# Narrow attention: scores per head in column groups, query zeros by DMA, all copies of turned probabilities on ACT

## The chip, the cores and the metric

The kernel runs on one core of a Trainium2 chip. A core has five engines, each with its own instruction queue that is worked off in order: TensorE (PE, matrix products; its weight loads are shown as PEld), VectorE (DVE), ScalarE (ACT), GpSimd (POOL) and SyncE (SP, which issues the DMA transfers here). They wait for each other by semaphores alone. The metric is the device time of one execution in microseconds (us).

## The reference

The whole is a two-layer perceiver on x of 32 sequences x 32 tokens x 512 numbers (1024 tokens). Each of the six sublayers is added to x after a layer norm:

```python
x = x + _L0_xattn_ref(_layernorm(x, axis=-1), ctx_512, ...)   # wide cross attention
x = x + _L0_attn_ref(_layernorm(x, axis=-1), ...)             # narrow self attention: "sa"
x = x + _L0_ffn_ref(_layernorm(x, axis=-1), ...)              # "f0"
x = x + _L1_xattn_ref(_layernorm(x, axis=-1), ctx_512, ...)   # narrow cross attention: "xa"
x = x + _L1_attn_ref(_layernorm(x, axis=-1), ...)             # wide self attention: "wa"
x = x + _L1_ffn_ref(_layernorm(x, axis=-1), ...)              # "f1"
```

The change touches sa and xa. Both have 16 heads of 32 numbers, 32 queries and 32 keys per sequence and head. The core of sa, which is like that of xa but for the mask and the biases:

```python
scores = jnp.einsum('bsnh,btnh->bnst', k, q) / math.sqrt(HEAD_SIZE)
scores = jnp.triu(scores) + -10000.0 * jnp.tril(ones, k=-1)
attn = jax.nn.softmax(scores, axis=2)
out = jnp.einsum('bnkq,bnkh->bqnh', attn, v)
return out.reshape(b, s, NUM_HEADS * HEAD_SIZE) @ Wo + bo
```

## The kernel before

Tokens lie in NT = 8 tiles of 128, four sequences of 32 tokens each (BPT = 4); the 512 columns in DC = 4 chunks of 128, four heads of 32 each (GH = 4). X holds the residual stream. Each sublayer is a function with blocks of its own; a block holds one instruction stream per engine, and the next block starts on every engine when all have ended the one before.

`narrow_attention` runs two blocks. The first is `narrow_projections`. DVE normalizes the eight tiles (`ln_vector`: small instructions on 128x8 numbers at lines 182 to 195, among them L184, then one L201 a tile), PE turns each tile (L256), ACT copies it out (L265) and DVE forms a low-order remainder (L222), since large products are made of three products with high and low parts (`split_product`, L138 to L140). After the fifth copy ACT splits the first two weight chunks (L1269; DVE the low part, L1313). In xa, PE makes a key product with the raw latents (L1223) after each turned tile. Then PE makes the query chunks (and in sa the key chunks and values). ACT copies the queries (L1299, L1301) into `qd`, a view of the buffer BIG with the axes chunk, sequence and 128 columns. `qd` is block-diagonal: head h of a chunk has its 32 numbers on partitions 32h to 32h+31 in columns 32h to 32h+31, and the rest is zero. POOL writes the zeros for each chunk at the block's start (L1211, four clears of 128x4096 numbers), and ACT's first copy of a chunk waits for its clear (`q_clear`).

The second block is `narrow_attend`. Per tile t:

- PE, score (L1387): for each of 4 sequences and 4 chunks one product, 128 columns of `qd` as weights, 32 keys moved. A product of float32 operands shows up as two loads and two multiplications, so a tile has 32 pairs in the trace.
- DVE, before the exponential: scale and mask (L1092; in sa L1097 too), maximum (L1099), subtract (L1101). ACT: exponential (L1105). DVE, after it: sum, reciprocal, multiply (L1110 to L1114).
- PE, turn (L1122): four transposes of the probabilities.
- Spread: the turned probabilities go into the block-diagonal `probsT`, one copy per sequence of the tile: two on ACT (L1142), two on DVE (L1129). POOL clears `probsT` once (L1082).
- PE, value (L1398): per head a product of 32 columns of v as weights and 128 columns of `probsT` moved, into the head's 32 output partitions; heads go round the four groups of 32 output columns.
- ACT copies the contexts (L1429), DVE forms their low part (L1443), PE makes the output product (L138 to L140, 12 products of 512 columns), DVE adds it to X (L1450) and takes statistics for the next norm (L170).

In sa POOL adds the output bias to X at the start of this block (L1377), and DVE's first L1450 waits for all eight adds.

The order is written out by `steps`: in round n, each part runs for tile n + ahead, in the order of the list. Before, the lists are

```python
PE:   (2, score), (0, value), (-1, output), (1, turn)
ACT:  (2, exp), (0, copy), (1, spread_scalar)
DVE:  (1, after_exp), (2, before_exp), (0, low), (-1, residual), (1, spread_vector)
```

`softmax_parts` is also used by the wide self attention (`wide_attend`), whose lists have no output part.

## Time and profile before

| | us |
|---|---|
| three runs | 1462.31, 1454.99, 1461.63 (median 1461.63) |
| profiled execution | 1460.48, its span 1458.7 |
| PE busy (share of the span) | 1247.9 (86%) |
| DVE busy | 976.6 (67%) |
| ACT busy | 687.6 (47%) |
| POOL busy | 451.9 (31%) |
| block of narrow_projections, sa | 532.4 to 627.4 |
| block of narrow_attend, sa | 627.4 to 720.9 |
| block of narrow_projections, xa | 902.4 to 961.7 |
| block of narrow_attend, xa | 961.7 to 1052.2 |

A share of busy time is a mean over stages with different limits. What a stage costs is read from its own timeline: which engine stands idle, what it waits for, and who waits for it. The granted clock of PE has two levels, 1.00 (2.4 GHz) and 0.50 (1.2 GHz); a window's figure is the mean of what was granted in it.

### The profile page before, as it was taken

The page shows a single profiled execution, that of the slowest core. Times are in us where ns is not written, and L with a number is a line of the kernel's source. Part 1 is how long each engine was busy: PE and PEld are TensorE (multiplying, and loading weights), DVE is VectorE, ACT ScalarE, POOL GpSimd, SP SyncE. Part 2 cuts the span into 40 slices and gives each one's busy share as a digit, 9 for nine tenths or more (in the row PEclk, how much of TensorE's full clock was granted, in tenths as well). Part 3 has the DMA queues.
Part 4 walks back from the last instruction along what each step waited for, and adds up shares of the span by engine and source line. Part 5 has one row for each costly group of instructions (what it writes and reads, how often), then busy time and mean ns, then how long its engine had stood idle before and what let it go on. Part 6 is the DMA issues. An engine that isn't in the chain of part 4 may idle for free. (4 is left out here: it accounts for less than half of the span.)

```text
span 1458.7 us, 17164 instructions
## 1 busy us (share of the span) xinstructions
PE 1247.9 (86%) x6258; PEld 938.0 (64%) x6274; DVE 976.6 (67%) x1567; ACT 687.6 (47%) x1198; POOL 451.9 (31%) x348
## 2 busy tenths in 40 slices
PE   5999998799999958999571265899699999899799
PEld 4666654588867846898430143578578887578555
DVE  6777786599974753358669996447676535567566
ACT  3565564688873517122165331632255513555273
POOL 1565555677830030040054762100035520000000
PEclk9999999899999988968886577877889997999899
DMA  4333431324323620010230001000111110046301
GB/s 165 126 119 118 131 103 40 82 70 123 83 71 118 245 94 0 1 37 1 72 137 0 0 1 58 1 30 1 37 47 48 44 31 14 0 173 245 116 1 58
DMA packets 64051, 103.69 MB, mean 71 GB/s; under 512 B 22400, under 2 KB 43232, under 8 KB 58848
## 3 DMA queue, kind: packets, MB, share of 16 engines
q1 hardware_dynamic: 63968, 102.59, 21.3%
q8 instruction: 51, 0.84, 0.2%
q14 instruction: 32, 0.26, 0.1%
HBM read 92.07 MB, written 10.50 MB: 70 GB/s over the span
## 5 line engine op out<-in xcount | busy, mean ns | idle before, releaser
L583 POOL TENSOR_TENSOR roped<-roped,turned 128x512 f32<-128x512 f32 x96 | 125.8, 1326 | 98.5 <-DVE turned L549 98.5
L1795 PE MATMUL PS<-ident,BIG 128*128 128x128 f32 x256 | 39.5, 321 | 72.9 <-DVE BIG L241 71.7
L256 PE MATMUL PS<-ident,HN 128*128 128x128 f32 x192 | 40.3, 355 | 69.8 <-DVE HN L201 49.6
L1795 PEld LDWEIGHTS PS<-ident,BIG 128*128 128x128 f32 x256 | 35.7, 167 | 78.2 <-issue 56.0
L256 PEld LDWEIGHTS PS<-ident,HN 128*128 128x128 f32 x192 | 29.9, 183 | 85.7 <-DVE HN L201 44.2
L549 DVE TENSOR_TENSOR roped<-PS,rope_q_sb 128x512 f32<-128x512 f32 x96 | 65.6, 683 | 16.6 <-ACT turned L489 12.6
L1211 POOL MEMSET BIG<- 128x4096 f32 x8 | 28.4, 3590 | 142.7 <-POOLq L860 110.1
L1873 ACT ACTIVATE f_hq<-PS,negm 128x512 bf16<-128x512 f32 x64 | 40.3, 690 | 67.8 <-PE PS L1795 67.7
L1782 PE MATMUL PS<-f_w,f_xq 128*128 128x512 bf16 x248 | 61.0, 400 | 10.2 <-ACT f_xq L267 9.4
L819 DVE TENSOR_REDUCE nmax<-PS 128x1 f32<-128x257 f32 x128 | 54.4, 425 | 20.9 <-PE PS L719 20.0
L1883 POOL TENSOR_TENSOR BIG<-BIG,f_b 128x2048 f32<-128x2048 f32 x8 | 37.6, 4735 | 99.0 <-DMA f_beta<-in_beta 98.4
L719 PE MATMUL PS<-kT,BIG 128*128 128x257 f32 x256 | 62.7, 389 | 2.5 <-ACT kT L783 2.5
L138 PE MATMUL PS<-wa_HT,wa_wqk 128*128 128x512 f32 x160 | 63.2, 395 | 1.6 <-DVE wa_HT_low L222 1.6
L768 ACT ACTIVATE PS<-PS,nmax 128x257 f32<-128x257 f32 x128 | 57.2, 447 | 12.8 <-DVE nmax L819 12.8
L139 PE MATMUL PS<-wa_HT_low,wa_wqk 128*128 128x512 f32 x160 | 62.8, 393 | 0.0
L140 PE MATMUL PS<-wa_HT,wa_wqk_low 128*128 128x512 f32 x160 | 62.8, 392 | 0.0
L1805 PE MATMUL PS<-f_w,f_hq 128*128 128x512 bf16 x248 | 59.2, 394 | 0.4
L1587 POOL TENSOR_TENSOR BIG<-BIG,wa_turned 128x512 f32<-128x512 f32 x32 | 46.7, 1458 | 39.6 <-DVE wa_turned L1609 39.6
L719 PEld LDWEIGHTS PS<-kT,BIG 128*128 128x128 f32 x256 | 49.3, 194 | 11.1 <-ACT kT L783 2.7
L952 PE MATMUL PS<-wa_out_w,wa_out_part 128*128 128x512 f32 x128 | 51.0, 398 | 5.8 <-DVE wa_out_part_low L989 5.4
L201 DVE TENSOR_SCALAR HN<-X,meanvar,rstd 128x512 f32<-128x512 f32 x48 | 38.0, 801 | 23.7 <-PE PS L256 23.5
L138 PE MATMUL PS<-HT,wq 128*128 128x512 f32 x128 | 52.2, 408 | 1.6 <-DVE HT_low L222 1.6
(279 smaller groups left out, 3746.6 us busy)
## 6 DMA issues: line engine op xcount, KB each, us to landing
raw<-in_ffw SPq DMA_DIRECT2D x16, 1024.0 KB, 4.9
xo_raw<-in_ffw SPq DMA_DIRECT2D x8, 1024.0 KB, 5.7
f_w<-ternary SPq DMA_DIRECT2D x4, 2048.0 KB, 10.6
wa_out_raw<-in_ffw SPq DMA_DIRECT2D x8, 1024.0 KB, 5.6
wa_raw<-in_wqk SPq DMA_DIRECT2D x20, 256.0 KB, 2.6
wq_raw<-in_wq SPq DMA_DIRECT2D x16, 256.0 KB, 2.6
kv<-in_ctx SPq DMA_DIRECT2D x32, 128.0 KB, 2.7
kt<-in_ctx SPq DMA_DIRECT2D x64, 64.0 KB, 2.6
```

What stands on the lines that cost most here:

```text
L138: pe.matmul(psum, w, x, start=(n == 0), stop=False)
L139: pe.matmul(psum, w, x_low, start=False, stop=False)
L140: ins = pe.matmul(psum, w_low, x, start=False, stop=(n == last))
L256: last = pe.transpose(PS[:, banks[t % 2], c * P:(c + 1) * P], HN[:, t % 2, c * P:(c + 1) * P], ident[:, :])
L549: return dve.tensor_tensor(by_batch(dst), by_batch(src), table(k, m), ALU.mult)
L583: added = pool.tensor_tensor(roped[:, h % 2, m, cols], roped[:, h % 2, m, cols], turned[:, m, cols], ALU.add)
L719: pe.matmul(PS[:, g, 0:L], by_batch[:, b, g * P:(g + 1) * P], kT[:, b % 2, 0:L], start=True, stop=True).then_inc(score_done, 1)
L768: act.activation(PS[:, g, 0:L], PS[:, g, 0:L], ACT.Exp, bias=nmax[:, b % 2, g:g + 1], accum_out=rsum[:, b % 2, g:g + 1]).then_inc(exp_done, 1)
L819: dve.tensor_reduce(nmax[:, b % 2, g:g + 1], PS[:, g, 0:L], AX_X, ALU.max, negate=True).then_inc(max_done, 1)
L1782: last = pe.matmul(up_banks(n)[:, f * 512:(f + 1) * 512], xq[:, d, t * P:(t + 1) * P], w1[:, d, at:at + 512], start=(d == 0), stop=(d == D ...
L1795: last = pe.transpose(PS[:, f, c * P:(c + 1) * P], hid[:, t, k * P:(k + 1) * P], ident[:, :])
L1805: last = pe.matmul(PS[:, DOWN_BANKS[t % 2], :], hq[:, t % 2, k, :], w2[:, k, :], start=(k == 0), stop=(k == FC - 1))
```

## The change

It has these parts:

- Scores: instead of one product with 128 weight columns per sequence and chunk, four products with 32 weight columns each, one per head, each into its own 32 output partitions. The contraction still runs over 128 partitions, so the zeros are still needed. The buffer's view is now called `q`.
- The zeros come by DMA: a new input `zeros` of 128x1024 numbers (512 KB) is loaded four times into each of four chunks, 16 transfers in all, issued by SP behind the block's own loads. ACT waits for the four transfers of a chunk.
- In sa the bias for X is loaded in the projections' block, and POOL adds it there, after the last of the eight normalizations, instead of in the attend block.
- In narrow attentions all four spread copies are on ACT (`shared` is False); wide attention keeps two and two.
- New lists: PE (0, value), (-1, output), (1, turn), (3, score); ACT (0, copy), (1, spread), (2, exp); DVE without the spread. `steps` starts one round earlier. ACT's split of the output weights moves from ahead of the copy of tile 0 to ahead of the exponential of tile 1.

```diff
     out["ident"] = np.eye(P, dtype=f32)
+    out["zeros"] = np.zeros((P, 1024), f32)
     return {k: np.ascontiguousarray(v.astype(f32)) for k, v in out.items()}
...
-        def softmax_parts(name, stack, scale, mask, multiply):
+        def softmax_parts(name, stack, scale, mask, multiply, shared):
...
                     pe.wait_ge(spread_a, t - 1)
-                    pe.wait_ge(spread_v, t - 1)
+                    if shared:
+                        pe.wait_ge(spread_v, t - 1)
                 for g in range(G):
...
                 before_spread(act, t)
-                spread(t, (0, 1), lambda o, i: act.activation(o, i, ACT.Copy)).then_inc(spread_a, 1)
+                spread(t, (0, 1) if shared else range(BPT), lambda o, i: act.activation(o, i, ACT.Copy)
+                       ).then_inc(spread_a, 1)
...
                 pe.wait_ge(spread_a, t + 1)
-                pe.wait_ge(spread_v, t + 1)
+                if shared:
+                    pe.wait_ge(spread_v, t + 1)
...
-            for n in range(-2, NT + 1):
+            for n in range(-3, NT + 1):
                 for ahead, part in parts:
...
-        def narrow_projections(name, use, cross, qd, kT, v):
+        def narrow_projections(name, use, cross, q, kT, v, bo, bias_done):
...
                 wv_high_done, wv_low_done = sem(name + "_wv_high"), sem(name + "_wv_low")
-                q_clear = sem(name + "_q_clear")
+                q_clear = [sem(f"{name}_q_clear{c}") for c in range(DC)]
+                bo_in = sem(name + "_bo_in")
                 proj_done = sem(name + "_proj")
...
                         sp.dma_start(bv[:, :], dram["bv0"]).then_inc(w_in, 16)
-
-                @block.gpsimd
-                def _(pool):
+                        sp.dma_start(bo[:, :], dram["bo0"]).then_inc(bo_in, 16)
                     for c in range(DC):
-                        pool.memset(qd[:, c].rearrange("p b k -> p (b k)"), 0.0).then_inc(q_clear, 1)
+                        for i in range(4):
+                            sp.dma_start(q[:, c, i * B // 4:(i + 1) * B // 4, :].rearrange("p b k -> p (b k)"),
+                                         dram["zeros"]).then_inc(q_clear[c], 16)
+
+                if not cross:
+                    @block.gpsimd
+                    def _(pool):
+                        pool.wait_ge(bo_in, 16)
+                        for t in range(NT):
+                            pool.wait_ge(ln_norm, use * NT + NT)
+                            pool.tensor_tensor(X[:, t, :], X[:, t, :], bo[:, :], ALU.add).then_inc(bias_done, 1)
...
                             if j == 0:
-                                act.wait_ge(q_clear, m + 1)
+                                act.wait_ge(q_clear[m], 64)
                             n = 2 * m + j
...
                                 lo = h * HD
-                                dst = qd[lo:lo + HD, m, j * B // 2:(j + 1) * B // 2, h * S:(h + 1) * S]
+                                dst = q[lo:lo + HD, m, j * B // 2:(j + 1) * B // 2, h * S:(h + 1) * S]
                                 src = PS[lo:lo + HD, PROJ_RING[n % 2], :].rearrange("p (b s) -> p b s", s=S)
...
-        def narrow_attend(name, scale, mask, multiply, cross, qd, kT, v):
+        def narrow_attend(name, scale, mask, multiply, cross, q, kT, v, bias_done):
...
                 wo_low = sb(name + "_wo_low", [P, DC, D], F32R, stack=stack)
-                bo = None if cross else sb(name + "_bo", [P, D], stack=stack)
-                o_in, bo_in = sem(name + "_o_in"), sem(name + "_bo_in")
+                o_in = sem(name + "_o_in")
                 wo_high_done, wo_low_done = sem(name + "_wo_high"), sem(name + "_wo_low")
...
                 out_done, added = sem(name + "_out"), sem(name + "_added")
-                bias_done = sem(name + "_bias")
-                sm = softmax_parts(name, stack, scale, mask, multiply)
+                sm = softmax_parts(name, stack, scale, mask, multiply, False)
                 PV_BANK, OUT_BANK = (4, 5), (6, 7)
...
                     sp.dma_start(wo_raw[:, :, :], dram["wo1x" if cross else "wo0a"]).then_inc(o_in, 16)
-                    if not cross:
-                        sp.dma_start(bo[:, :], dram["bo0"]).then_inc(bo_in, 16)
...
                     sm["clear"](pool)
-                    if not cross:
-
-                        pool.wait_ge(bo_in, 16)
-                        for t in range(NT):
-                            pool.tensor_tensor(X[:, t, :], X[:, t, :], bo[:, :], ALU.add).then_inc(bias_done, 1)
...
                                 at = c * P + b % BPT * S
-                                last = pe.matmul(PS[:, SCORE_BANK[t % 2], at:at + S], qd[:, c, b, :],
-                                                 kT[:, c, b * S:(b + 1) * S], start=True, stop=True)
+                                for h in range(GH):
+                                    lo = h * S
+                                    last = pe.matmul(PS[lo:lo + S, SCORE_BANK[t % 2], at:at + S],
+                                                     q[:, c, b, lo:lo + S], kT[:, c, b * S:(b + 1) * S],
+                                                     start=True, stop=True)
                         last.then_inc(sm["score_done"], 1)
...
-                    steps((2, score), (0, value), (-1, output), (1, lambda t: sm["turn"](pe, t)))
+                    steps((0, value), (-1, output), (1, lambda t: sm["turn"](pe, t)), (3, score))
...
                     def copy(t):
-                        if t == 0:
-                            act.wait_ge(o_in, 16)
-                            act.activation(wo[:, :, :], wo_raw[:, :, :], ACT.Copy).then_inc(wo_high_done, 1)
                         act.wait_ge(sm["pv_done"], t + 1)
...
-                    steps((2, lambda t: sm["exp"](act, t)), (0, copy), (1, lambda t: sm["spread_scalar"](act, t)))
+                    def exp(t):
+                        if t == 1:
+                            act.wait_ge(o_in, 16)
+                            act.activation(wo[:, :, :], wo_raw[:, :, :], ACT.Copy).then_inc(wo_high_done, 1)
+                        sm["exp"](act, t)
+
+                    steps((0, copy), (1, lambda t: sm["spread_scalar"](act, t)), (2, exp))
...
                     steps((1, lambda t: sm["after_exp"](dve, t)), (2, lambda t: sm["before_exp"](dve, t)),
-                          (0, low), (-1, residual), (1, lambda t: sm["spread_vector"](dve, t)))
+                          (0, low), (-1, residual))
                     tile_stats(dve, NT - 1, added)
...
-                qd = BIG[:, :].rearrange("p (c b k) -> p c b k", c=DC, b=B)
+                q = BIG[:, :].rearrange("p (c b k) -> p c b k", c=DC, b=B)
+                bo = None if cross else sb(name + "_bo", [P, D], stack=stack)
+                bias_done = sem(name + "_bias")
                 kT = sb(name + "_kT", [P, DC, TOK], stack=stack)
                 v = sb(name + "_v", [P, NT, D], stack=stack)
-                narrow_projections(name, use, cross, qd, kT, v)
-                narrow_attend(name, scale, mask, multiply, cross, qd, kT, v)
+                narrow_projections(name, use, cross, q, kT, v, bo, bias_done)
+                narrow_attend(name, scale, mask, multiply, cross, q, kT, v, bias_done)
...
             with stack:
-                sm = softmax_parts("wa", stack, float(1.0 / np.sqrt(np.float32(HD1))), 2, False)
+                sm = softmax_parts("wa", stack, float(1.0 / np.sqrt(np.float32(HD1))), 2, False, True)
                 o_done, o_copied = sem("wa_o_done"), sem("wa_o_copied")
...
```

## Rows read from the trace of the kernel before

**Rows 1.** Line 184: count, ns (least, median, most), first and last start.

```profile
L184 DVE TENSOR_SCALAR veps<-meanvar x6: 170/172/2822, 11.2 to 1372.6; 128x8 f32<-128x8 f32 x6
```

**Rows 2.** Timeline, start of sa: start us, duration us, engine, line, operation.

```profile
532.43 10.46 POOL L1211 MEMSET BIG<- 128x4096 f32 x3 [110.12 <-POOLq L860]
...
552.30 1.14 ACT L1269 ACTIVATE sa_w<-sa_wqkv 128x512 fp32r<-128x512 f32 x2
```

**Rows 3.** Timeline, start of wide attention (same columns).

```profile
1052.22 0.80 SPq L1512 DMA_DIRECT2D wa_raw<-in_wqk  x2
...
1055.42 1.97 PE L256 MATMUL PS<-ident,HN 128*128 128x128 f32 x8 [5.38 <-DVE HN L201]
...
1061.75 0.60 ACT L265 ACTIVATE wa_HT<-PS 128x512 fp32r<-128x512 f32 x1 [0.94 <-PE PS L256]
```

**Rows 4.** Timeline, start of xa.

```profile
902.36 14.19 POOL L1211 MEMSET BIG<- 128x4096 f32 x4 [32.56 <-POOLq L1971]
...
902.73 0.42 SPq L1201 DMA_DIRECT2D xa_lat<-in_lat  x1
...
914.07 1.92 PE L1223 MATMUL PS<-xa_lat,xa_wkv 128*128 128x512 f32 x2
...
916.88 1.12 PE L256 MATMUL PS<-ident,HN 128*128 128x128 f32 x4 [0.91 <-DVE HN L201]
```

**Rows 5.** Timeline, PE's turns: tiles 1, 2, 3, 7 (sa), 2, 7 (xa).

```profile
649.41 1.12 PE L1122 MATMUL PS<-ident,sa_comp 128*128 128x128 f32 x4
...
663.88 0.60 PE L1122 MATMUL PS<-ident,sa_comp 128*128 128x128 f32 x4
...
671.77 0.60 PE L1122 MATMUL PS<-ident,sa_comp 128*128 128x128 f32 x4
...
708.99 0.60 PE L1122 MATMUL PS<-ident,sa_comp 128*128 128x128 f32 x4
...
996.40 0.60 PE L1122 MATMUL PS<-ident,xa_comp 128*128 128x128 f32 x4
...
1040.27 0.60 PE L1122 MATMUL PS<-ident,xa_comp 128*128 128x128 f32 x4
```

**Rows 6.** Timeline, PE's score and value products in sa, half clock, then full.

```profile
640.74 6.88 PE L1387 MATMUL PS<-sa_kT,BIG 128*128 128x32 f32 x32
...
647.54 1.94 PE L1398 MATMUL PS<-sa_probsT,sa_v 128*32 128x128 f32 x32
...
664.32 3.66 PE L1387 MATMUL PS<-sa_kT,BIG 128*128 128x32 f32 x32
...
667.91 1.08 PE L1398 MATMUL PS<-sa_probsT,sa_v 128*32 128x128 f32 x32
```

**Rows 7.** Timeline, DVE and ACT in a tile of sa's attend block.

```profile
672.20 0.69 DVE L1443 TENSOR_TENSOR sa_aT_low<-PS,sa_aT 128x512 fp32r<-128x512 f32 x1 [1.32 <-ACT sa_aT L1429]
...
672.41 1.19 ACT L1142 ACTIVATE sa_probsT<-PS 32x512 f32<-32x512 f32 x2 [0.25 <-PE PS L1122]
...
674.12 1.40 DVE L1129 COPY sa_probsT<-PS 32x512 f32<-32x512 f32 x2
...
681.46 0.69 DVE L1443 TENSOR_TENSOR sa_aT_low<-PS,sa_aT 128x512 fp32r<-128x512 f32 x1 [1.32 <-ACT sa_aT L1429]
```

**Rows 8.** Windows: length, busy us by engine, granted clock, DMA share, GB/s.

```profile
634.00:638.00 4.00, 4.00 (x21) 4.00 (x20) 3.20 (x5) 0.63 (x1) 4.00 (x4) 0.50 0.00 0
...
738.00:740.00 2.00, 2.00 (x12) 0.97 (x11) 1.60 (x5) 1.98 (x2) 0.00 (x0) 1.00 1.01 414
```

**Rows 9.** DMA issues: count, KB each, median us from issue to landing.

```profile
sa_wqkv<-in_wqkv SPq DMA_DIRECT2D x1, 3072.0 KB, 10.1
...
xa_lat<-in_lat SPq DMA_DIRECT2D x1, 512.0 KB, 4.4
```

**Rows 10.** Timeline, ACT in sa: query copies of first and last chunk.

```profile
559.77 2.74 ACT L1301 ACTIVATE BIG<-PS,sa_bqk 32x512 f32<-32x512 f32 x4
...
579.73 5.54 ACT L1301 ACTIVATE BIG<-PS,sa_bqk 32x512 f32<-32x512 f32 x8
```

## The prediction, made before the result was known

> **What bounds the kernel now.** I read the page's busy shares first: TensorE (PE) leads over the whole span, DVE follows. But the change touches two sublayers only, "sa" (532 to 721 us) and "xa" (902 to 1052 us), so the question is who ends last there, and that is read from the timeline of each place.
>
> At the start of both sublayers it is not PE. L184 is a DVE instruction on 128x8 elements; four of its six executions take 0.17 us, but the longest 2.82 [rows 1], and the two long ones are those of sa and xa, where POOL clears the query buffer meanwhile, four clears of some 3.5 us [rows 2]. The whole normalization waits with it: sa's block begins at 532.43, and only at 552.30, behind the fifth copy on ACT, are the weights split [rows 2]. The same code runs at the start of wide attention, where POOL clears nothing: first transposes 3.20 us after the block's start (1052.22 to 1055.42), fifth copy at 9.53 us [rows 3], against 19.9 us for the split in sa. In xa the second tile's transposes start 14.5 us after the block's start [rows 4].
>
> In the attend blocks I read the steady stretch of sa. At full clock PE needs 7.89 us a tile (turns at 663.88 and 671.77, no gap between [rows 5]): score 3.66, value 1.08 [rows 6], output and turn the rest. DVE needs more: its L1443 comes every 9.26 us (672.20, 681.46). It waits 1.32 us each tile for ACT's copy, which is queued behind ACT's exponential, which waits for DVE's own L1101; and two copies of the turned probabilities take DVE 1.40 us [rows 7]. So PE runs ahead for some tiles, then stands, and can lose its clock. Turn 2 to turn 7 takes 45.11 us in sa and 43.87 in xa, where five steps of 7.89 would be 39.5 [rows 5]. Before turn 2 PE is busy without a break and still at half clock (granted 0.50 in 634 to 638 [rows 8]); the score of 6.88 us belongs there [rows 6].
>
> **The change part by part.**
> *Zeros by DMA in place of the POOL clears.* Eight clears leave POOL. In sa the fifth copy comes at 9.5 us after the start; the weights are then the next to be late: they land 10.1 us after their issue [rows 9], so the split moves from 19.9 to about 10.2 us. Gain 9.7 us. All that follows in the block, PE's products and ACT's query copies, moves by as much. In xa the first transposes come at 3.2 us; the key product behind them needs the latents, issued at 902.73, 4.4 us to landing [rows 4, 9], so 4.8 us after the start; it takes 1.92 us at half clock [rows 4], and the second tile's transposes start at 6.8 instead of 14.5. Gain 7.7 us.
> What is added: 16 DMAs of 512 KB a sublayer, 8.39 MB, issued by SP behind the sublayer's own loads. At 0.42 us each [rows 4] SP is done with them 9 us into the block and has nothing else queued there. The nearest rate is that of the feed-forward loads, 414 GB/s [rows 8]: 5.07 us for a chunk of four DMAs. In sa the loads ahead end some 11 us after the start, so the chunks are clear at 16.1, 21.2, 26.2 and 31.3 us. ACT wants the first at 17.7 and the last at 37.6 us (first copies at 559.77 and 579.73, less 9.7 [rows 10]; the two between are 6.2 apart). Hidden, with 1.6 us to spare at the tightest. In xa 2 MB stand ahead instead of 3.6, so there is more to spare. If that cover is gone, ACT waits, and PE behind it: priced below.
> *Bias adds into the projections.* The eight POOL adds of sa run now after the last normalization, beside DVE's weight splits. If an add holds DVE as the clears did, one split in each of ACT's chunks of 5.54 us [rows 10] is late; a split waits for that chunk anyway, so I take nothing, and 1 us at most. The reader of the sums, the first residual, comes some 60 us later. In the attend block the adds lay beside PE's half-clock stretch, where PE was the bound: nothing is gained there.
> *Scores in column groups.* Per tile, 32 load and multiply pairs (128 columns loaded, 32 moved) become 128 pairs (32 loaded, 32 moved). No row shows this shape. The old pair costs 3.66/32 = 114 ns; if it goes by columns loaded, the new one costs 29 ns and the score stays at 3.66 us. The value product has the same load and the same groups with 128 columns moved: 1.08/32 = 34 ns, 1.94/32 = 61 ns at half clock [rows 6]. If the price is per pair, a score is 4.3 us (7.8 for 6.88 at half clock); if it goes by columns moved over four groups, a quarter: 1.08 us. I take 3.66 us, unchanged, since the old score's row is the same work, and keep both ends.
> The Trainium skill has a rule against this part: "TensorEngine Tiling (Array Packing)", section "Instruction Overhead", says that every matmul costs some 60 cycles and that an already small dimension should give no tiling factor. At 2.4 GHz that would be an estimated 25 ns, so 3.2 us for 128 of them, and the sum would fall by about 7 us; no run so far shows this shape.
> *Order and copies.* PE's own sequence of products is unchanged (turn 0, score 2, value 0, turn 1, score 3, ...). On ACT the copy of contexts and the spread now stand ahead of the next exponential, so DVE's 1.32 us wait goes; two copies (1.40 us) leave DVE, two more (1.19 us) join ACT [rows 7]. DVE then needs 9.26 - 1.32 - 1.40 = 6.5 us a tile. ACT's chain is: turn start to first copy 0.64 us (671.77 to 672.41), four copies 2.38, value 1.08, the output's share of PE's 7.89 (2.6), latencies 0.3: 7.0 us. The exponential queued behind the four copies hides behind the score. So PE is the last, with 7.89 us a tile, without gaps, and should keep its clock.
> Up to turn 2 PE is the bound at half clock before and after: nothing. From turn 2 to turn 7: four steps of 7.89 and, for the last, which has no score left, 7.0: 38.6 us. Gains 6.5 us in sa and 5.3 in xa. From turn 7 to the end nothing changes: four copies on ACT end when the two pairs ended.
> **Sum**: 9.7 + 7.7 + 6.5 + 5.3 = 29.2 us. The profiled execution took 1460.5 us (its span is 1458.7); the median of the three runs is 1461.6, so it stands for them. 1460.5 - 29.2 = 1431.3: I say 1431, and 1422 to 1440 for small misses in these terms.
>
> **The rivals.**
> *Slower: PE stays at half clock.* The step from turn 1 to turn 2, mostly at half clock, takes 14.5 us (649.41 to 663.88 [rows 5]), 6.6 more than 7.89. Were all ten later steps like that: 66 us lost against 29.2 gained, 1497 us. It decides from 4.4 of the ten steps. For it: pure scores run at half clock though PE is busy all the time [rows 8]. Against it: the steps of 7.89 held full clock through a score, and PE has fewer gaps after the change.
> *Cheaper scores.* At 1.08 us (1.93 at half clock) ACT's chain is the bound from the start: adding up score, softmax, turn, spread and weight copy, turn 2 comes about 26 us after the block's start instead of 36.5, and five steps of 7.0 follow instead of 38.6: 14 us more a sublayer, 1404 us. A clock that rises during the scores would give as much. For it: the groups are separate columns, and the value product moves 128 columns in 34 ns. Against it: 34 ns is also what a load of 32 columns would take by the old pair's rate.
> *Dearer scores.* 34 ns a pair: four scores at half clock 0.9 more, four at full clock 0.66: 6 us a sublayer, 1443 us.
> *Zeros late.* All 16 transfers read one 512 KB array. At half the rate sa's last chunk lands at 51.5 us, 13.9 late, and xa loses at most as much: 1445 to 1459 us. That the change does nothing at all can't be, since the clears leave POOL for certain; only such losses can use up the gain.
>
> **How the numbers follow.** The forecast has 0.45, cheaper scores or an earlier clock 0.20 (1400 to 1422), dearer scores, late zeros or a few tiles at half clock 0.20 (1440 to 1453), losses that use up the gain 0.07, the slow clock 0.08. About 0.5%, 7.3 us, is what a measurement of this kernel can tell from no change: faster is 0.85, same 0.07, slower 0.08. The range runs from 1405, which takes in nearly all of the cheap end, to 1453, which takes in the dear end and most of the late zeros; about 2 in 10 lie outside.
>
> **What would show it.** In the profile after: all six L184 at 0.17 us, first transposes 3.2 us after the start of both blocks, the split of sa at 10.2 us; ACT's first query copy of each chunk not waiting for a DMA; 128 score pairs in 3.66 us; no wait of L1443 for ACT; turn steps of 7.9 us with PE without gaps. The prediction is wrong if the granted clock stays at 0.5 beyond turn 2, if score pairs are far from 29 ns, or if ACT waits for zeros.

## The result, and the profile after

The changed kernel takes 1403.89 us (median of four runs, 1398.62 to 1406.93) against 1458.31 us of the kernel before, measured beside it (median of four, 1453.66 to 1462.31). The ratio is 0.9624, with a 95% interval of 0.9575 to 0.9673. The forecast was 1431.0 us with a range of 1405 to 1453: the direction was right, but the gain is 54 us where 29.2 were forecast, and the time lies 1 us below the range. It is the time of the rival "cheaper scores" (1404), which had, together with an earlier clock, a chance of 0.20.

The profiled executions (1460.5 us before; 1398.62 us after, span 1396.7) show where the gain lies. Blocks are measured from the first instruction of one to the first of the next.

| block | before, us | after, us | gain forecast | gain measured |
|---|---|---|---|---|
| sa, projections | 95.0 | 85.1 | 9.7 | 9.9 |
| sa, attend | 93.5 | 72.3 | 6.5 | 21.3 |
| xa, projections | 59.4 | 50.7 | 7.7 | 8.6 |
| xa, attend | 90.5 | 69.5 | 5.3 | 21.0 |

The four gains add up to 60.8 us, more than the 54 between the medians: the profiled execution after is the fastest of its four, 5.3 us below their median, and the one before lies 2.2 us above its own. The feed-forward between sa and xa, where nothing was edited, takes 177.0 to 181.5 us in the profiled executions of this document, at a mean granted clock of 0.77 to 0.71; a few us between two profiles can be such variation.

The projections did what the forecast said; the miss is in the two attend blocks. In the new file L185 is the old L184, L1124 the turn, L1144 ACT's copies of turned probabilities, L1282 the weights' split, L1393 the score, L1405 the value, L1453 the low part of the contexts.

First the projections: the group of L185, then the timeline of sa's start (start us, duration us, engine, line, operation).

```profile
L185 DVE TENSOR_SCALAR veps<-meanvar x6: 171/172/172, 12.8 to 1310.6; 128x8 f32<-128x8 f32 x6
...
535.06 0.33 SPq L1209 DMA_DIRECT2D sa_wqkv<-in_wqkv  x1
...
537.05 17.03 SPq L1215 DMA_DIRECT2D BIG<-in_zeros  x16
...
538.26 1.97 PE L257 MATMUL PS<-ident,HN 128*128 128x128 f32 x8 [5.39 <-DVE HN L202]
...
545.26 1.15 ACT L1282 ACTIVATE sa_w<-sa_wqkv 128x512 fp32r<-128x512 f32 x2
...
552.56 2.74 ACT L1314 ACTIVATE BIG<-PS,sa_bqk 32x512 f32<-32x512 f32 x4
```

No L185 is stretched any more [rows 1 had 2.82 us]; the transposes start 3.2 us and the split 10.2 us after the block's start, both as forecast. None of ACT's query copies waited for a DMA (the first is shown), so the zeros are hidden.

Then the timeline of sa's attend block: its start, and tiles 1 to 3.

```profile
620.19 0.33 SPq L1377 DMA_DIRECT2D sa_wo_raw<-in_wo0a  x1
620.25 1.93 PE L1393 MATMUL PS<-sa_kT,BIG 128*32 128x32 f32 x203 [1.05 <-PEq L1173]
...
626.87 0.96 PE L1393 MATMUL PS<-sa_kT,BIG 128*32 128x32 f32 x53 [4.69 <-issue]
...
636.65 1.94 PE L1393 MATMUL PS<-sa_kT,BIG 128*32 128x32 f32 x128
...
644.07 0.60 PE L1124 MATMUL PS<-ident,sa_comp 128*128 128x128 f32 x4
644.60 1.30 PE L1393 MATMUL PS<-sa_kT,BIG 128*32 128x32 f32 x128
644.70 2.39 ACT L1144 ACTIVATE sa_probsT<-PS 32x512 f32<-32x512 f32 x4 [3.76 <-PE PS L1124]
...
647.14 1.08 PE L1405 MATMUL PS<-sa_probsT,sa_v 128*32 128x128 f32 x32 [1.25 <-ACT sa_probsT L1144]
...
651.05 0.60 PE L1124 MATMUL PS<-ident,sa_comp 128*128 128x128 f32 x4
...
652.17 0.68 DVE L1453 TENSOR_TENSOR sa_aT_low<-PS,sa_aT 128x512 fp32r<-128x512 f32 x1
...
680.45 0.60 PE L1124 MATMUL PS<-ident,sa_comp 128*128 128x128 f32 x4
```

A score of 128 pairs (a weight load and a product each) takes 1.30 us at full clock, 10.2 ns a pair, and 1.94 us at half clock; the old 32 pairs took 3.66 and 6.88 [rows 6]. Turns now come every 6.98 us (644.07, 651.05; one step of sa takes 8.5, at half clock in part), and PE waits 1.25 us in each tile for ACT's four copies: ACT's chain is the bound, not PE. L1453 no longer waits for ACT [rows 7 had 1.32 us]. Turn 2 comes 23.9 us after the block's start (36.5 before); turns 2 to 7 take 36.4 us (45.1 before). In xa these are 22.7 and 34.8 us (34.7 and 43.9 before). From turn 7 to the block's end it is 12.0 us in all four cases.

### The profile page after: what moved, and what is told of

It reads as the page before. It is cut to its first block and busy times, and to the rows that moved or that the text cites. A ratio compares the mean times of both kernels' runs of the same rounds, so it can differ in the third digit from the quotient of the medians.

```text
span 1396.7 us, 20247 instructions
## 1 busy us (share of the span) xinstructions
PE 1177.4 (84%) x7810; PEld 866.3 (62%) x7810; DVE 926.9 (66%) x1535; ACT 706.2 (51%) x1230; POOL 421.4 (30%) x340
## 5 line engine op out<-in xcount | busy, mean ns | idle before, releaser
L1807 PE MATMUL PS<-ident,BIG 128*128 128x128 f32 x256 | 36.5, 304 | 72.9 <-DVE BIG L242 71.7
L1807 PEld LDWEIGHTS PS<-ident,BIG 128*128 128x128 f32 x256 | 32.7, 157 | 78.9 <-issue 55.9
L550 DVE TENSOR_TENSOR roped<-PS,rope_q_sb 128x512 f32<-128x512 f32 x96 | 65.6, 683 | 18.2 <-ACT turned L490 12.6
L1794 PEld LDWEIGHTS PS<-f_w,f_xq 128*128 128x128 bf16 x256 | 26.2, 103 | 41.0 <-ACT f_xq L268 10.3
L954 PE MATMUL PS<-wa_out_w_low,wa_out_part 128*128 128x512 f32 x128 | 50.6, 396 | 0.0
```

The source lines that it names most:

```text
L550: return dve.tensor_tensor(by_batch(dst), by_batch(src), table(k, m), ALU.mult)
L1794: last = pe.matmul(up_banks(n)[:, f * 512:(f + 1) * 512], xq[:, d, t * P:(t + 1) * P], w1[:, d, at:at + 512], start=(d == 0), stop=(d == D ...
L1807: last = pe.transpose(PS[:, f, c * P:(c + 1) * P], hid[:, t, k * P:(k + 1) * P], ident[:, :])
```

## The experiments

The theory after the result: the price of the score was the failed term. The rivals: ACT's new list and the moved copies brought the gain, or the zeros did more than counted. "Turn 2" is the time from the block's start to the turn of tile 2, in sa; "step" the mean of the five steps from turn 2 to turn 7; both are from one profiled execution each, which lies up to 7.3 us from the median of its row (e2's took 1442.21 us, its fastest of seven). Ratios are to the kernel before, with 95% intervals. Line numbers shift a little from run to run.

| kernel | us | ratio | turn 2 | step sa / xa |
|---|---|---|---|---|
| before | 1458.31 | 1 | 36.5 | 9.02 / 8.77 |
| change | 1403.89 | 0.9624 (0.9575 to 0.9673) | 23.9 | 7.28 / 6.97 |
| e1: change with wide scores | 1432.77 | 0.9820 (0.9785 to 0.9854) | 34.7 | 8.34 / 8.65 |
| e2: narrow scores alone | 1449.51 | 0.9932 (0.9906 to 0.9958) | 32.5 | 8.98 / 8.09 |
| e3: zeros by DMA alone | 1437.05 | 0.9841 (0.9802 to 0.9879) | 35.1 | 9.38 / 8.33 |
| e4: copies and lists alone | 1450.04 | 0.9954 (0.9927 to 0.9981) | 30.1 | 8.64 / 8.64 |
| e5: POOL's clears later | 1435.75 | 0.9838 (0.9801 to 0.9874) | 34.9 | 8.77 / 8.32 |
| e10: zeros and scores | 1430.87 | 0.9799 (0.9782 to 0.9816) | 31.9 | 9.33 / 8.40 |
| e11: change, copies shared | 1412.38 | 0.9672 (0.9652 to 0.9692) | 27.7 | 8.20 / 6.99 |
| e14: change, ACT's old list | 1411.01 | 0.9676 (0.9644 to 0.9707) | 27.8 | 7.42 / 6.96 |
| e13: change, bias adds back | 1403.71 | 0.9623 (0.9593 to 0.9653) | 24.9 | 7.28 / 6.96 |

### What the scores are worth in the changed kernel (e1)

```diff
-                                for h in range(GH):
-                                    lo = h * S
-                                    last = pe.matmul(PS[lo:lo + S, SCORE_BANK[t % 2], at:at + S],
-                                                     q[:, c, b, lo:lo + S], kT[:, c, b * S:(b + 1) * S],
-                                                     start=True, stop=True)
+                                last = pe.matmul(PS[:, SCORE_BANK[t % 2], at:at + S], q[:, c, b, :],
+                                                 kT[:, c, b * S:(b + 1) * S], start=True, stop=True)
```

> The changed kernel with the old score products: per pair of a sequence and a 128-column chunk one product of 128 columns instead of four of 32; zeros by DMA, copies on ACT and the new order stay. Theory 'price of the score': the part of the gain that the forecast missed (54 us against 29) came from the score, which was taken at 3.66 us a tile and took 1.30 at full clock and 1.94 at half. With the old products the tile is then PE's again: the turns step by about 7.9 us instead of 7.0, turn 2 starts about 36 us into the attend block instead of 24, the attends take some 87 and 85 us (72.3 and 69.5 in the changed kernel), and the time is 1431 us, 1425 to 1436. Rival 'order and copies': the start got shorter because the score was moved behind the turn and DVE lost its copies; then turn 2 stays at 24 to 26 us, the attends at 70 to 76 us, and the time is 1404 to 1411 us.

1432.77 us. This is the world of the forecast, a score at its old price with all else changed, and it takes the forecast's time within 2 us; in part by luck. In xa turn 2 comes 4.9 us earlier than before (29.8 for 34.7), where nothing was forecast, and the five steps give 0.6 us where 5.3 were; in sa these are 1.8 us and 3.4 of 6.5. Its timeline, and the granted clock (windows: start, end, length, busy us of PE, PEld, DVE, ACT and POOL, clock, DMA share, GB/s):

```profile
656.16 0.60 PE L1124 MATMUL PS<-ident,sa_comp 128*128 128x128 f32 x4
656.59 3.66 PE L1391 MATMUL PS<-sa_kT,BIG 128*128 128x32 f32 x32
664.05 0.60 PE L1124 MATMUL PS<-ident,sa_comp 128*128 128x128 f32 x4
...
673.50 0.60 PE L1124 MATMUL PS<-ident,sa_comp 128*128 128x128 f32 x4
...
668.00:670.00 2.00, 2.00 (x36) 1.49 (x36) 1.93 (x4) 0.58 (x1) 0.00 (x0) 0.70 0.00 0
670.00:672.00 2.00, 2.00 (x6) 1.54 (x5) 1.90 (x4) 0.02 (x1) 0.00 (x0) 0.50 0.00 0
```

The first step is 7.89 us, exactly the forecast's PE tile. The next is 9.45: PE, busy for the whole of both windows, is at half clock from about 669 to 672. That slower step comes again and again, so the mean is 8.34, and gives back part of what the forecast counted. Nor is all that separates e1 from the change the price of a score at full clock: e6, below, has about that price and takes 14.2 us less than e1.

### One part alone (e2 to e5, e13)

e2 puts only the narrow products into the kernel before (e1's diff the other way), e3 only the zeros' DMAs, e4 only the lists and the four copies on ACT.

> The kernel before with the narrow score products alone: POOL's clears, the shared copies and the old order stay. Theory 'price of the score': a score takes 1.3 us at full clock and 1.9 at half clock; the start up to turn 2 gets shorter by 10 to 12.6 us in each of the two attends, and after it the turns go on stepping by the 9.3 us that DVE's chain took in the kernel before; the time is 1434 to 1441 us. The projections stay at 95.0 and 59.4 us. Rival 'order and copies': the start keeps turn 2 at 34 us or later and the time is 1452 to 1459 us.

1449.51 us: neither theory. The scores are as cheap there as in the change, and still turn 2 comes at 32.5 us. In its timeline, at the value of tile 1:

```profile
649.89 1.89 ACT L1428 ACTIVATE sa_wo<-sa_wo_raw 128x2048 fp32r<-128x2048 f32 x1
651.81 2.29 DVE L1443 TENSOR_TENSOR sa_wo_low<-sa_wo_raw,sa_wo 128x2048 fp32r<-128x2048 f32 x1 [2.50 <-ACT sa_wo L1428]
...
654.74 1.40 DVE L1129 COPY sa_probsT<-PS 32x512 f32<-32x512 f32 x2
656.28 1.93 PE L1401 MATMUL PS<-sa_probsT,sa_v 128*32 128x128 f32 x32 [7.31 <-DVE sa_probsT L1129]
```

PE has 7.31 us to spare and spends them waiting for DVE's two copies, which are queued behind the low half of the output weights (2.29 us), which waits for ACT's copy of these weights, which the old list has behind an exponential. A second chain of nearly PE's length was there all along, and PE's half-clock scores had covered it.

> The kernel before with the zeros by 16 DMAs on SP's queue instead of four clears on POOL, nothing else. The forecast gave this part 9.7 us in the first narrow attention and 7.7 in the second, by POOL's clears holding VectorE's small operations (L184 at 2.8 us instead of 0.17): 1440 to 1444 us, with projections of about 85 and 51 us instead of 95.0 and 59.4. Rival 'the zeros are no help by themselves' (the weights' landing or TensorE sets the projections anyway, and the 18.5 us that the two projections gained came from another part of the change): 1454 us or more.

1437.05 us, 3 us below the theory's range. Its projections take 86.2 and 51.1 us, as forecast. The rest of its 21.7 us lies elsewhere: sa's attend is 0.5 us longer, xa's 4.2 and the feed-forward 3.8 us shorter, though nothing in them was edited. The feed-forward's part is no more than it varies by from profile to profile (177.0 to 181.5 us). Why xa's attend got shorter, in e5 too (86.4 us for 90.5), stays open.

> The kernel before with all four copies of turned probabilities on ACT and the changed order of the lists; the old scores, POOL's clears and the bias adds in the attend block stay. The forecast's steps gave this 6.5 us in the first attend and 5.3 in the second (turns step by 7.9 us, set by TensorE, instead of 9.3; nothing at the start): 1445 to 1451 us. Rival 'order and copies are what brings the 42 us that the two attends gained': 1415 to 1425 us. Third way: with the dear score ahead of the value, and no copy left on DVE, nothing is gained, 1455 to 1460 us.

1450.04 us, as the forecast had it, but not as it had it made up: turn 2 comes 6.4 us earlier in sa, where nothing was expected, and the step is 8.64 instead of 7.89. How much of the 6.4 us is due to the lists is uncertain: e1 has the same lists and copies and takes 34.7 us there. In e4 the score of tile 3 ran at full clock, in 3.88 us; in e1 it ran at half, in 6.88.

e5 edits the kernel before:

```diff
+                    pool.wait_ge(ln_norm, use * NT + NT)
                     for c in range(DC):
                         pool.memset(qd[:, c].rearrange("p b k -> p (b k)"), 0.0).then_inc(q_clear, 1)
```

> The kernel before, with POOL's clears of the query tensor held until all eight norms are done, and no DMA of zeros. Theory 'POOL's clears stretch VectorE's small operations' (L184, six of them at 2.8 us instead of 0.17, stand under the clears): the projections of the first narrow attention fall from 95.0 to 86 us or a little more, if the later clears don't hold ACT's query copies instead; of the second from 59.4 to 51 to 55; the time is 1440 to 1447 us, about what the DMA of zeros alone gives (1437.05). Rival 'the gain of the zeros is that POOL's work is gone, wherever it stands': the clears then stretch other work of VectorE or hold ACT, and the time is 1452 us or more.

1435.75 us, 4 us below the theory's range, with no DMA of zeros. Its L184 and its start of sa:

```profile
L184 DVE TENSOR_SCALAR veps<-meanvar x6: 171/171/172, 11.3 to 1347.6; 128x8 f32<-128x8 f32 x6
...
545.41 1.15 ACT L1270 ACTIVATE sa_w<-sa_wqkv 128x512 fp32r<-128x512 f32 x2
...
548.94 13.91 POOL L1212 MEMSET BIG<- 128x4096 f32 x4 [123.79 <-DVE HN L201]
```

So it was the overlap of the clears with the normalization that cost time, not POOL's work: one wait in the old kernel gives what 16.8 MB of transfers give. The Trainium skill, "SBUF — State Buffer", section "Who interferes with whom", says that DVE and GpSimd share a pair of ports that one of them holds exclusively for an instruction. The trace agrees as far as it goes: L184 took up to 2.82 us beside clears of some 3.5 us, and 0.17 in e5 and in the change, where no clear lies beside it.

e13 has the bias adds in the attend block again:

```diff
                     sm["clear"](pool)
+                    if not cross:
+                        pool.wait_ge(bo_in, 16)
+                        for t in range(NT):
+                            pool.tensor_tensor(X[:, t, :], X[:, t, :], bo[:, :], ALU.add).then_inc(bias_done, 1)
```

> The changed kernel with the bias adds back where they were: the bias is loaded and POOL adds it to X at the start of sa's attend block, not at the end of its projections. The forecast took nothing for this part, 1 us at most. Theory 'nothing': 1402 to 1406 us. Rival 'POOL's adds hold VectorE where it is now on the path': in the kernel with zeros and scores but the old order, VectorE's instructions of the start took 0.92 to 1.66 us instead of 0.69 beside these adds, some 3 us in all; turn 2 of sa then comes at 26 to 28 us instead of 23.9, and the time is 1406 to 1409 us.

1403.71 us: nothing, as the forecast took it.

### Two parts together (e10, e11, e14)

> The kernel before with zeros by DMA and the narrow scores, but with the shared copies and the old order. The zeros alone gave 21.7 us, the narrow scores alone 9.2, the copies and the order alone 8.7, all three 54.8: 15 us more than the three by themselves. Theory 'two chains of equal length' (in the old kernel TensorE's dear scores and VectorE's list with its copies and the low halves each hold the start and the steps; one has no worth without the other): without the copies and the order the scores add only their 9 us, and the time is 1425 to 1431 us, with turn 2 some 32 us into the block. Rival 'the 15 us belong to scores and zeros together' (an undisturbed start): 1404 to 1415 us, with turn 2 at 24 to 27 us.

1430.87 us: with zeros and narrow scores, but the old lists and copies, 27 us are missing. (PE's list, though written anew in the change, gives the same sequence of products; what differs is ACT's list, the place of the copies and that of the bias adds, which e13 found worth nothing.) In its timeline the value of tile 1 waits as in e2:

```profile
646.23 1.40 DVE L1130 COPY sa_probsT<-PS 32x512 f32<-32x512 f32 x2
...
647.77 1.94 PE L1402 MATMUL PS<-sa_probsT,sa_v 128*32 128x128 f32 x32 [7.32 <-DVE sa_probsT L1130]
```

e11 is the change with two of the four copies on DVE again (first diff); e14 the change with ACT's old list and the old place of the weights' copy (second):

```diff
-                sm = softmax_parts(name, stack, scale, mask, multiply, False)
+                sm = softmax_parts(name, stack, scale, mask, multiply, True)
...
-                          (0, low), (-1, residual))
+                          (0, low), (-1, residual), (1, lambda t: sm["spread_vector"](dve, t)))
```

```diff
-                    steps((0, copy), (1, lambda t: sm["spread_scalar"](act, t)), (2, exp))
+                    steps((2, lambda t: sm["exp"](act, t)), (0, copy), (1, lambda t: sm["spread_scalar"](act, t)))
```

> The changed kernel with the copies of turned probabilities shared again, two on ACT and two on VectorE (last in VectorE's list of a step), the new order of TensorE's and ACT's lists kept. Theory 'VectorE's list is the second chain': with 2.8 us of copies a tile VectorE has some 9.1 us of work a tile, the steps go from 7.0 to 9 us or a little more, and turn 2 comes later, at 26 to 32 us: the time is 1425 to 1440 us. Rival 'the order did it, not the place of the copies' (score behind the turn, the weights' copy ahead of the second exponential): steps of 7.0 to 7.5 us, 1404 to 1412 us.

1412.38 us, 0.4 us above the rival's range, with longer steps in sa than it had. The expectation had counted the two copies as 2.8 us; the row's 1.40 us is both, so DVE's list is 6.4 us (nine instructions of some 0.68 and one of 0.25) and 1.4, 7.8 us in sa and, without the second of the mask's two steps, 7.1 in xa, which is what the steps show (8.20 with some half clock, 6.99).

> The changed kernel with ACT's old list: exponential two tiles ahead, then the context copy, then the copies of turned probabilities (all four on ACT), and the output weights' copy ahead of the first context copy. TensorE's list, VectorE's list, scores and zeros are those of the change. Theory 'ACT's order is a chain of its own': the exponential waits for VectorE, and the copies that the value needs are queued behind it; turn 2 comes at 28 to 32 us instead of 23.9, the steps go to 8 us or more, and the time is 1418 to 1432 us. Rival 'the old list costs nothing once VectorE has no copies' (the exponential's operand is ready before ACT comes to it): 1403 to 1410 us.

1411.01 us, between the two. The steps are as after the change; only the start is longer (turn 2 at 27.8 us in sa).

```profile
645.01 0.63 ACT L1106 ACTIVATE sa_comp<-sa_comp 128x512 f32<-128x512 f32 x1 [4.46 <-DVE sa_comp L1102]
...
646.29 0.69 DVE L1450 TENSOR_TENSOR sa_aT_low<-PS,sa_aT 128x512 fp32r<-128x512 f32 x1 [1.32 <-ACT sa_aT L1436]
```

The old list keeps ACT waiting for DVE at the exponential and DVE for ACT at the low part, 1.32 us as in [rows 7]. So ACT's new list alone is worth 7 us here, the moved copies 8.5 (no execution of e11 or e14 is as fast as the slowest of the change, 1406.93), and without either 27 are lost: the sum of the two is 15.6. The rest comes when DVE's copies meet the old list: both the start and the step are then longer (e10 against e11: turn 2 at 31.9 and 27.7 us, steps of 9.33 and 8.20 in sa). It wasn't taken apart further.

### Why a narrow score is cheap (e6, e12)

```diff
+                        for h in range(GH):
                             for b in range(t * BPT, (t + 1) * BPT):
                                 for c in range(DC):
                                     at = c * P + b % BPT * S
-                                    for h in range(GH):
```

> The changed kernel with the score's three loops turned round: the head outermost, so that 32 products in a row write the same 32 rows of PSUM from the same 32 columns of the array, where the changed kernel steps through the four column groups with each product. The 128 loads and products and their data are the same. Theory 'groups side by side' (a pair takes 10 ns because products of different column groups overlap): a pair in a row in the same group costs 27 ns or more, the price of a 128-column pair in the kernel before (29 ns), a score takes 3.4 us or more, the turns step by 7.6 us or more, and the time is 1420 to 1434 us. Rival 'small loads are cheap' (a load and a product of 32 columns cost 10 ns whatever the group): the score stays at 1.3 us at full clock, the steps at 7.0, the time at 1402 to 1407 us.

e12 goes through heads 0 and 1 in turn, then 2 and 3:

```diff
+                        for pair in range(0, GH, 2):
                             for b in range(t * BPT, (t + 1) * BPT):
                                 for c in range(DC):
                                     at = c * P + b % BPT * S
-                                    for h in range(GH):
+                                    for h in (pair, pair + 1):
```

> The changed kernel with the score's products in two sweeps: heads 0 and 1 in turn for all 16 pairs of sequence and chunk, then heads 2 and 3; so that neighbours lie in two column groups, where the changed kernel goes round four and the kernel with runs of one group took 30 ns a pair. Theory 'a group is busy for 30 ns, and groups work side by side': two groups give 15 ns a pair, a score of 1.95 us at full clock; four would give 7.5 and the measured 10 ns is then the rate at which pairs come in. Rival 'any change of group is enough': 10 ns, 1.3 us. In both cases ACT's chain of 7.0 us a tile covers most of it, and the time is 1403 to 1409 us.

The timelines of e6 and e12, a score at full clock in each:

```profile
954.04 0.60 PE L1124 MATMUL PS<-ident,xa_comp 128*128 128x128 f32 x4
954.57 3.84 PE L1393 MATMUL PS<-xa_kT,BIG 128*32 128x32 f32 x125
...
962.17 0.60 PE L1124 MATMUL PS<-ident,xa_comp 128*128 128x128 f32 x4
```

```profile
668.36 2.13 PE L1394 MATMUL PS<-sa_kT,BIG 128*32 128x32 f32 x128
```

In runs of one group a pair takes 3.84/125 = 30.7 ns, in two groups 16.6, in four 10.2: two groups halve the price nearly, four stop short of a quarter. The loads and products are the same, so the order of the groups makes the price. One rival is left: in the change four neighbours in a row also move the same keys, in e12 two, in e6 none. The value's products share no operand from head to head, and still move 128 columns in 34 ns a pair [rows 6], 3.8 columns a ns, while an output product of 512 columns goes by every 0.23 us, 2.2 a ns. So products in different groups run side by side without a shared operand; whether shared keys add to it wasn't tried.

With e6's order the score has about its old price at full clock, 3.9 us for 3.66, the step is 8.13 us and the time 1418.53 us (ratio 0.9713, 0.9684 to 0.9743), 1.5 us below its theory's range. e12 takes 1403.96 (two executions), since 0.8 us more of score hide behind ACT's chain.

But e6 takes 14.2 us less than e1, although its score is no cheaper at full clock. What differs most in the traces is the granted clock. The same stretch of sa's attend block (a window as above), first in e1, then in e6:

```profile
624.50:654.00 29.50, 29.50 (x180) 27.98 (x181) 19.34 (x28) 9.58 (x14) 0.56 (x1) 0.50 0.05 19
```

```profile
624.50:654.00 29.50, 25.78 (x669) 23.44 (x666) 23.19 (x36) 13.19 (x20) 0.43 (x1) 1.00 0.05 17
```

e1's PE is busy without a break and at half clock, where a score takes 6.88 us; e6's, less busy, is at full clock, and its turn 2 comes at 25.1 us in sa and 25.5 in xa (e1: 34.7 and 29.8). So the 29 us between e1 and the change aren't the price of a score at full clock alone: e6, which pays that price, loses 14.6 of them, and the other 14.2 go with the half clock at which the wide products ran. Why the clock stays up in e6 and not in e1 isn't shown.

### What bounds it now (e7 to e9)

In the changed kernel PE stands for 4.69 us in the middle of the second score with nothing to wait for ("issue", at 626.87), while the output weights' load fills the DMA engines. e7 holds this load until the second score is done.

```diff
+                    sp.wait_ge(sm["score_done"], 2)
                     sp.dma_start(wo_raw[:, :, :], dram["wo1x" if cross else "wo0a"]).then_inc(o_in, 16)
```

> The changed kernel with the load of the output weights held until the second score of the block is done. In the changed kernel TensorE stops for 4.7 us (first attend) and 4.4 us (second) in the middle of the second score, after some 200 and 230 products, while this 1 MB load fills the DMA engines. Theory 'instructions come behind the load' (the products come faster than their instructions, which arrive by the same DMA engines): without the load the second score goes through in 1.3 us, the hole is under 1 us, turn 0 comes about 1 us earlier and the block ends 1 to 2 us earlier, if the weights (4.8 us to land) are still in time for ACT's copy: the time is 1400 to 1403 us. Rival 'the hole is the instruction supply alone' (a program that has run straight into 256 loads and products has no more of them at hand, load or not): the hole stays at 4 us or more in both attends and the time at 1403 to 1406 us.

```profile
619.57 1.93 PE L1394 MATMUL PS<-sa_kT,BIG 128*32 128x32 f32 x203 [1.05 <-PEq L1173]
623.86 0.81 PE L1394 MATMUL PS<-sa_kT,BIG 128*32 128x32 f32 x53 [2.35 <-issue]
624.70 0.33 SPq L1378 DMA_DIRECT2D sa_wo_raw<-in_wo0a  x1
```

The hole is halved, in xa too (2.33 us for 4.39), so each theory is half right: PE stops after the same 203 pairs with or without the load, and the load doubles the stop. PE's pace isn't the reason: in e6 and e12 the first 203 pairs take 5.99 and 3.14 us instead of 1.93, PE stops after the same 203, for 0.64 and 3.32 us, and goes on 6.6 and 6.5 us after the block's start, as in the change (6.6; in e7 4.3).

```profile
621.42 5.99 PE L1393 MATMUL PS<-sa_kT,BIG 128*32 128x32 f32 x203 [1.05 <-PEq L1173]
...
628.04 1.76 PE L1393 MATMUL PS<-sa_kT,BIG 128*32 128x32 f32 x53 [0.64 <-issue]
```

These two lines are e6's. So what PE lacks seems to come at a time of its own after the block's start, which the load puts off by some 2.3 us. That it is PE's instructions is only argued. The time of e7, 1401.62 us (ratio 0.9603, 0.9576 to 0.9629), can't be told from the change's.

e8 puts PE's output ahead of the value in its list, to fill the wait of 1.25 us; e9 does so from the third step on.

```diff
-                    steps((0, value), (-1, output), (1, lambda t: sm["turn"](pe, t)), (3, score))
+                    steps((-1, output), (0, value), (1, lambda t: sm["turn"](pe, t)), (3, score))
```

> The changed kernel with TensorE's list of a step in the order output of the last tile, value, turn, score instead of value, output, turn, score; nothing else. In the changed kernel TensorE waits 1.25 us a tile at the value for ACT's last copy of turned probabilities, and ACT waits for the value. Theory 'ACT's chain is the step' (turn to copies 1.2, copies 2.4, value 1.1, context copy, and then output and turn before the next copies): with the output ahead of the value it fills the wait, the chain is turn, copies, value, turn, and the step falls from 7.0 to 5.9 to 6.6 us, the time to 1391 to 1400 us. Rival 'another chain takes its place at once' (the context copy and its low half, which the output one step later waits for, or VectorE's 6.3 us of work a tile with its waits for the exponential): the step stays at 6.8 us or more and the time within 1402 to 1408 us.

1399.41 us (ratio 0.9590, 0.9555 to 0.9625): turn 2 comes at 27.3 us, and the steps are 6.93 in sa and 6.05 in xa. So the theory's step came in xa alone, and the time can't be told from the change's either.

```diff
+                    for n in range(-3, NT + 1):
+                        first = ((0, value), (-1, output)) if n <= 1 else ((-1, output), (0, value))
+                        for ahead, part in first + ((1, lambda t: sm["turn"](pe, t)), (3, score)):
```

> The changed kernel with TensorE's order output, value, turn, score from the third step on (step 2 of tile numbers), and the changed kernel's order value, output, turn, score up to there. With the output first in all steps the steps fell (to 5.8 to 7.1 us) but turn 2 came 27.3 us into the block instead of 23.9, since the first output waits for the low halves of the output weights on VectorE and held the value behind it. Theory 'the first output was in the way': turn 2 comes at 24 us again, the steps stay at 5.8 to 7 us, and the time is 1399.4 less 3 us for each of the two attends, 1390 to 1396 us. Rival 'VectorE and the half clock set the rest' (what the start gives back is lost again over the next tiles): 1398 to 1404 us.

```profile
643.04 0.60 PE L1124 MATMUL PS<-ident,sa_comp 128*128 128x128 f32 x4
...
648.76 0.66 PE L1124 MATMUL PS<-ident,sa_comp 128*128 128x128 f32 x4
...
655.86 0.66 PE L1124 MATMUL PS<-ident,sa_comp 128*128 128x128 f32 x4
...
638.00:642.00 4.00, 3.90 (x16) 2.81 (x9) 3.86 (x7) 0.60 (x1) 0.00 (x0) 0.50 0.01 4
```

1392.75 us (ratio 0.9542, 0.9525 to 0.9559): better than both kernels, and its interval lies below the change's. The steps are 5.5 to 7.5 us; turn 2 is at 25.9 us, not 24, since its first output falls into a stretch of half clock. Its two attends take 70.1 and some 68.3 us, 3.4 us less than the change's together. Of the 6.7 us between the two profiled executions 3.0 more lie ahead of sa, where nothing was edited, so only the 3.4 can be put down to the order.

## Why the prediction was wrong

- **The price of the score**, "I take 3.66 us, unchanged, since the old score's row is the same work": this step failed. It measured 1.30 us (1.94 at half clock, where the old one took 6.88), near the lower bound of 1.08 (1.93) that the prediction had from columns moved over four groups. The old row's price held for loads of all 128 columns; 32-column products in rotating groups overlap (30.7 ns a pair in one group, 10.2 in four). The nearer row was the value [rows 6], which loads 32 columns into rotating groups as the new score does: it bounds the pair at 34 ns and, with three quarters of the moved columns gone, left room for 8.5. The prediction had both ends and took the middle.
- **The rule weighed there**: the Trainium skill, "TensorEngine Tiling (Array Packing)", section "Instruction Overhead", gives every matmul some 60 cycles, by which a score would take an estimated 3.2 us at 2.4 GHz, 25 ns a product. The trace differs: a pair took 10.2 ns. The same page of the Trainium skill, section "Key Properties", says that tiles load and multiply in parallel; e6, e12 and the change agree with that.
- **"So PE is the last, with 7.89 us a tile"**: right for the old score (e1: 7.89) and wrong with the new one. ACT's chain of 7.0 us, which the prediction had added up and put second, is the step (6.98). Its 0.3 us of "latencies" stands in no row, but the sum came out.
- **"Up to turn 2 PE is the bound at half clock before and after: nothing"**: wrong, 12.6 us in sa and 12.0 in xa. Alone, the scores bring turn 2 of sa from 36.5 to 32.5 us, lists and copies to 30.1 (34.7 in e1, with the zeros); together they bring it to 23.9. e6, which differs from e1 in the score alone, does nearly as well, 25.1 us, with a score of the old price at full clock. So what had bound PE there was the score of 6.88 us at half clock, which the narrow score, 1.94 us there, takes away. The forecast priced edits one by one against the chain that was last; only its rival "cheaper scores" worked out the next chain, and its 26 us for turn 2 and steps of 7.0 came close.
- **Order and copies**, 6.5 + 5.3 us: alone they gave 8.7 in the time (e4), and in e1 they met the sum in other places than forecast. **Half clock in busy steps** wasn't in the forecast either: in e1 it takes 1.6 us of every second step or so.
- **Zeros by DMA**: right, 9.9 and 8.6 us for 9.7 and 7.7. Within it "SP is done with them 9 us into the block" was wrong: the 16 issues took 17.0 us in sa, not 0.42 us each. Nothing behind them was in a hurry. **Bias adds** at nothing: right (e13). **From turn 7 to the end nothing**: right.
- **The slow clock** (1497) did not come: the granted clock was 0.50 early in the block and 1.00 through tiles 2 and 3.

```profile
626.00:630.00 4.00, 3.12 (x128) 2.60 (x128) 2.85 (x5) 1.01 (x2) 0.00 (x0) 0.50 0.01 4
640.00:660.00 20.00, 16.39 (x508) 13.21 (x497) 17.68 (x30) 9.09 (x16) 0.00 (x0) 1.00 0.01 3
```

## What to carry to other kernels

Where an operation has a shape that the trace doesn't show, take its price from the row that shares its mechanism (here the rotating column groups), not from the row that does the same work; where the bounds lie a factor of four apart, work the whole schedule out at both ends, since the bound changes with them, and at both levels of the clock: e1 and e6 have scores of about one price at full clock and lie 14 us apart. When two chains are nearly equal, cutting one shows little (9 us each), and cutting both shows far more than the sum (27 to 29 us for the second, with the zeros in): look for the next chain before pricing an edit at nothing. A stall beside another engine's work may go with a later start of that work as well as with its removal.

## What the chip showed that was not expected

- A load of 32 columns and a product of 32 columns cost 30.7 ns in one column group, 16.6 in two, 10.2 in four, at full clock.
- At the start of sa's attend block PE stopped after 203 such pairs, with nothing that the profile shows to wait for, and went on 6.3 to 7.0 us after the block's start in every run with narrow scores and a load of 1 MB there, whatever the pace of the pairs, and at 4.3 us in the run that held this load.
- The 16 issues of 512 KB on SP's queue took 17.0 and 12.2 us, up to 2.96 us for one, while the shortest of them took 0.43.
- PE fell to half clock in the middle of a stretch in which it was busy throughout (e1, 669 to 672 us), and held full clock in e6 through a stretch in which e1, busier, was at half (624.5 to 654 us).
